# A graph layer and a gated mixture of experts on one core: in slots without gathers, the first half of layer 2 is issued ahead of the first half of layer 3

### What is the reference?

```python
def _L0_gnn_ref(Xe, src, dst, W_dis):
    q = Xe @ W_dis.T * 0.25
    E = jnp.sum(q[src] * q[dst], axis=-1)          # one number per edge, 100000 edges
    aij, rij = jax.nn.relu(E), jax.nn.relu(-E)
    A_sum = segment_sum(aij, dst); R_sum = segment_sum(rij, dst)
    XeA_sum = segment_sum(Xe[src] * aij[:, None], dst)
    return (XeA_sum + Xe * R_sum[:, None]) / (A_sum + R_sum + 0.01)[:, None]

def _L0_ffn_ref(x, ...):                            # 8 experts, all of width 256
    w = jax.nn.softmax(mean(x, axis=0) @ Wr + br)
    h = relu(_bn(einsum('bfd,edh->bfeh', x, W1) + b1, ...))    # layer 1
    h = relu(_bn(einsum('bfeh,ehk->bfek', h, W2) + b2, ...))   # layer 2
    y = einsum('bfeh,ehd->bfed', h, Wo) + bo                   # layer 3
    return einsum('bfed,fe->bfd', y, w)

x = x + _L0_gnn_ref(_layernorm(x), src, dst, W_dis)            # 6250 rows of 256
x = x + _L0_ffn_ref(_layernorm(x)[None], ...)[0]
```

### What does the change do?

In a slot without a batch of gathers, TensorE's list has `layer_2(*two, 0)` before `layer_3(*three_, 0)` instead of after it. In the other slots its order stays. The lists of the other engines stay.

```diff
                     if slot < NE * NG and e == 1:
                         biases(slot // NE, 0)
+                    if k is None and two:
+                        layer_2(*two, 0)
                     if three_:
                         layer_3(*three_, 0)
-                    if two:
-                        layer_2(*two, 0)
                     if k is not None:
+                        if two:
+                            layer_2(*two, 0)
                         messages(k, 2)
                     if two:
                         layer_2(*two, 1)
```

### What did one profiled run look like?

The page is one execution under the profiler, slowest core; times in us unless marked ns, Lnnn a source line. Parts: engine busy times, 40 slices in busy tenths (PEclk is TensorE's granted clock), DMA queues, the critical chain, the costliest instruction groups (busy, mean ns, idle before and its releaser), DMA issues.

```text
span 1564.8 us, 29664 instructions
## 1 busy us (share of the span) xinstructions
PE 1403.7 (90%) x8986; PEld 1300.2 (83%) x8986; DVE 1201.5 (77%) x3231; ACT 1061.9 (68%) x2176; POOL 922.7 (59%) x941
## 2 busy tenths in 40 slices
PE   1492568999999999999999999999999999999997
PEld 1382447889989898989999998989898999898896
DVE  7872367788888888888888888888888887665654
ACT  2330346778787787777787777777787777676675
POOL 7402777777777777777777777777777771000000
PEclk9555689999999999999999999999999999999999
DMA  5854556677767677766667677767676674443443
GB/s 187 283 182 147 132 163 207 205 226 223 228 208 237 211 226 225 222 218 213 216 212 236 200 229 226 220 207 238 201 228 213 202 246 122 132 135 111 132 122 111
DMA packets 172657, 308.32 MB, mean 197 GB/s; under 512 B 40698, under 2 KB 73270, under 8 KB 172502
## 3 DMA queue, kind: packets, MB, share of 16 engines
q1 hardware_dynamic: 128582, 176.99, 35.5%
q0 software_dynamic: 43920, 129.43, 28.1%
HBM read 285.68 MB, written 20.64 MB: 196 GB/s over the span
## 4 chain that ended last, share of the span: by engine, by line
PE 64%; DVE 10%; ACT 7%; issue 6%; POOL 3%; DMA 1%; DVEq 0%; SPq 0%; ACTq 0%; POOLq 0%
PE bank L820 17%; PE bank L825 9%; PE bank L827 9%; PE bank L826 9%; PE bank L869 5%; PE bank L870 5%; PE bank L871 5%; POOL rows L794 3%; ACT rows L972 2%; ACT h_f L989 2%; DVE acc L1217 2%; PE bank L889 1%; PE bank L810 1%; DVE e_sc L1098 1%; DVE acc L1121 1%
## 5 line engine op out<-in xcount | busy, mean ns | idle before, releaser
L794 POOL DMA_INDIRECT rows<-xn_table,step x880 | 868.7, 987 | 292.1 <-issue 269.2
L972 ACT ACTIVATE rows<-rows 128x256 f32<-128x256 f32 x880 | 396.0, 500 | 181.5 <-DVE rows L1100 181.5
L820 PE MATMUL bank<-rows,hot 128*128 128x258 f32 x1760 | 468.8, 391 | 17.7 <-issue 17.4
L989 ACT ACTIVATE h_f<-bank,bn_c,bn_s 128x384 f32<-128x384 f32 (+1 forms) x544 | 352.7, 648 | 160.9 <-PE bank L827 156.8
L820 PEld LDWEIGHTS bank<-rows,hot 128*128 128x128 f32 x1760 | 329.3, 194 | 58.1 <-issue 27.6
L869 PE MATMUL bank<-wh,h_hi 128*128 128x256 f32 x784 | 245.1, 313 | 20.2 <-issue 15.8
L1195 DVE TENSOR_TENSOR h_lo<-h_f,h_hi 128x384 fp32r<-128x384 f32 (+1 forms) x272 | 148.0, 545 | 119.9 <-ACT h_hi L996 99.0
L870 PE MATMUL bank<-wh,h_lo 128*128 128x256 f32 x784 | 220.8, 282 | 0.0
L871 PE MATMUL bank<-wl,h_hi 128*128 128x256 f32 x784 | 218.7, 279 | 0.0
L1121 DVE TENSOR_TENSOR acc<-acc,bank 128x258 f32 x440 | 183.8, 418 | 43.7 <-PE bank L820 40.9
L1200 DVE TENSOR_TENSOR h_lo<-h_f,h_hi 128x384 fp32r<-128x384 f32 (+1 forms) x272 | 146.1, 538 | 74.3 <-ACT h_hi L1002 73.9
(11 more groups left out here) (164 smaller groups left out, 1952.2 us busy)
## 6 DMA issues: line engine op xcount, KB each, us to landing
wl<-wl_rows SPq DMA_DIRECT2D x408, 256.0 KB, 3.7
hot_t<-dst_rows SPq DMA_DIRECT2D x110, 256.0 KB, 5.0
rows<-xn_table,step POOLq DMA_INDIRECT x880
xn_table<-xnq POOLq DMA_DIRECT2D x6, 1088.0 KB, 5.8
x_tile<-in_x SPq DMA_DIRECT2D x6, 1024.0 KB, 8.5
wl_rows<-wls SPq DMA_DIRECT2D x24, 256.0 KB, 3.9
xt_f<-xn_table SPq DMA_DIRECT2D x15, 384.0 KB
xg<-in_x SPq DMA_DIRECT2D x15, 384.0 KB
```

Source lines behind the costliest of these rows:

```text
L794: pool.indirect_dma_start(out=rows[:, r, s, :], out_offset=None, in_=table_ap, in_offset=bass.IndirectOffsetOnAxis(ap=step[:, r, s:s + 1], ...
L820: mm = M(prod[s % 2][:, 0:MW], hot[:, s, h, :], rows[:, k % RING, s * H + h, 0:MW], start=(h == 0), stop=(h == H - 1))
L972: A(rows[:, r, s, 0:D], rows[:, r, s, 0:D], ACT.Copy, scale=rows[:, r, s, D:D + 1]).then_inc(msg_ready, 1)
L989: A(h_f[:, m, 0:T], zed[m][:, 0:T], ACT.Relu, bias=bn_c[:, layer, 2 * e + m:2 * e + m + 1], scale=bn_s[:, layer, 2 * e + m:2 * e + m + 1]) ...
```

### What were the times without the change?

| | before |
|---|---|
| median of 3 runs | 1564.51 us (1563.45 to 1565.48) |
| profiled execution: its own time | 1566.6 us |
| profiled execution: span of the trace | 1564.8 us |
| TensorE busy with matmuls | 1403.7 us (90%) |
| VectorE busy | 1201.5 us (77%) |
| ScalarE busy | 1061.9 us (68%) |
| GpSimd busy | 922.7 us (59%) |
| TensorE's share of the chain that ended last | 64% |

### Faster or slower?

Run time went down by 1.1%.

The kernel takes 1547.07 us (median of 5 runs, 1545.49 to 1547.53) against 1563.45 us (1562.72 to 1565.48) measured beside it: a ratio of 0.9892, 95% interval 0.9878 to 0.9905, or 16.4 us less.

A forecast was written before the change was run, and what follows sets the result against it. TensorE was taken to set the pace in slots without gathers. Of 18.9 us of waits about 15 would go, less 4 taken off, leaving about 11: 1564.5 - 11 = 1553.5 us, range 1549.0 to 1558.5 us.

The forecast's parts named there:

- TensorE sets the pace there and loses its time ahead of layer 3: Slots without gathers: TensorE busy 46.00 of 50 us, with 17 waits of 14.9 us and two of 4.0 us before layer 3.
- the "issue" waits are really waits for the adding up: Ahead of layer 3's first half: TensorE idles 0.96 us for VectorE's adding up of the gated result, though the profile says "issue".
- I take off 4: Deduction of 4 us from about 15: last slot keeps its wait, some waits may lie in gather slots, ScalarE's detours show.
- ScalarE's detours: The next group's square root, for one, should show as longer waits ahead of layer 1; part of the 4 us deducted.
- The longer ones shrink by 1.04 us: Waits ahead of layer 3 up to 1.04 us vanish; those up to 1.6 and 2.0 us shrink by that much.
- The way to the other side: ScalarE empties layer 2's bank 0.2 us late in 34 slots, old waits return: about 1571 us; chance of over 0.2% slower 0.03.

### Why was the prediction right in its cause and too small?

The forecast was 11 us less, 1553.5 us; the kernel took 1547.07 us, 16.4 us less.

The main cause: in slots without gathers TensorE stood waiting ahead of the first half of layer 3 until VectorE had added up the result of the pair before, and it now does the first half of layer 2 in that time. Shown from two sides. With that wait taken away by two more banks and the order left as it was, the kernel took 1541.3 us. With the new order but the wait moved ahead of layer 2, where nothing covers it, it took 1557.0 us, against 1547.1 us for the change and 1563.5 to 1564.0 us for the kernel before.

- **That TensorE sets the pace there and loses its time ahead of layer 3** was right: 18.9 us of recorded waits, all in slots without gathers, became 3.4 us.
- **That the "issue" waits are really waits for the adding up** was right: two more banks took them away, from 18.9 to 0.6 us; and where the wait was moved ahead of layer 2, the profile itself named VectorE's adding up.
- **The step that failed is "I take off 4"**: from about 15 us of waits that would vanish, 4 us were taken off (for the last slot, for waits in slots with gathers, and for detours of ScalarE, such as the next group's square root), which left 11 us. The recorded waits of all kinds in fact fell by 15.1 us (19.7 to 4.6), as the sum before the deduction had it. Of the 19 waits ahead of layer 3 none lay in a slot with gathers. The last slot did keep 1.7 us. The 19 waits of the kernel before were three of 0.94 to 0.96 us, six of 1.08 to 1.55, eight of 0.55 to 0.60 and two of 1.99. Worked out wait by wait (each less the half put ahead of it: 1.04 us, 0.72 us where the group has two blocks, nothing in the last slot), covering alone would take 14.3 of the 18.9 us, an estimate; so less than 1 us had to come off the 15. ScalarE's detours, forecast as longer waits ahead of layer 1, cost 0.4 us net: the 0.8 us ahead of layer 1 went, and 1.2 us came ahead of layer 2 in the slots behind the exponential.
- **"The longer ones shrink by 1.04 us" missed a second mechanism.** The order also gives layer 2's first half to ScalarE earlier. In the slots with the square root, its table load started 5.46 instead of 7.48 us into the slot, and the following slot lost 0.22 us instead of 1.70. The new order with the wait uncovered kept 7.0 us of the gain (6.6 us by the traces, about 0.5 of them the clock at the end); moving only the square root in the old order brought 3.4 us. This is another cut through the same gain and is not to be added to it: most of what the hand-over shortens would have been covered anyway. Of the recorded waits ahead of layer 3, 15.5 us went, so beyond the 14.3 us that covering alone would take it added about 1.2 us, an estimate.
- **A term was missing: a recorded wait is shorter than what it costs.** In the slot read for the prediction the wait was recorded as 0.96 us, but layer 3's first matmul started 1.29 us behind the last one of layer 1, where 0.17 us is usual: a loss of 1.12 us. The record of a matmul (0.34 us) reaches beyond the start of the next one, and the wait is counted from its end. With 0.16 us for each, 22 waits before and 7 after, that is 2.4 us; with the 15.1 us it makes the 17.5 us by which these slots grew shorter. That it comes out so closely is in part luck: smaller losses that are not in this sum (the matmul behind a wait is followed after 0.20 instead of 0.12 us, the last matmuls of the kernel before ran at the lower clock, layer 2 starts late in the slots named below) are some 4 us on either side and about cancel. The Trainium skill (Perfetto Trace Analysis, Tensor Engine Instruction) says that the profiler estimates a matmul's end from its size; no run here shows the true end.
- **The way to the other side** (ScalarE late in emptying the bank that layer 2 needs) is real but small. The three new waits ahead of layer 2 behind the exponential are of this kind (released by ScalarE's taking of layer 1 out of its bank; 0.56 us each from start to start, 1.7 us in all). In six slots of two blocks, layer 2's first half starts 0.31 to 0.33 us behind layer 1 instead of 0.12; the layer 1 half that covers ScalarE is shorter there. That is about 1.2 us. In the ordinary slots of three blocks the 1.05 us suffice. Together it is about 3 us, against the 6.8 us (34 slots of 0.2 us) and the old waits on top that this way had been given.

### What carries over to other kernels?

When one engine waits ahead of a step for a result that the next step in its list doesn't need, exchanging the two covers the wait with work and adds none; ask what the step that moved ahead then waits for itself (here about 3 us, for ScalarE), and what it releases elsewhere (here that alone, with the wait left uncovered, brought 7.0 us). The wait can also be taken away at its root with a second buffer: here two idle banks in the old order gave more, a ratio of 0.9852 (0.9836 to 0.9869) against 0.9892 (0.9878 to 0.9905) for the change, each against the kernel before. When summing what a covering step can hide, go wait by wait: the deduction made by feel was over 3 us too large here. The Trainium skill (Perfetto Trace Analysis, Optimization Strategy) says that the same gap coming back on the engine that should be full can mean too few buffers; these runs agree, with 1541.3 us for the two more banks.

### What did the runs show of the hardware that was not expected?

A wait ahead of a matmul cost 1.12 us where the profile recorded 0.96 us, so sums of idle time on TensorE are too low; distances from start to start show the loss. The waits named "issue" ahead of layer 3 were waits for VectorE: with two more banks all 17 were gone, and once the wait stood ahead of another instruction, 12.0 us of the same waiting were put down to VectorE's line. ScalarE's square root with its table load held the engine for 1.41 us (1420.76 to 1422.17 us), and the relu that followed it needed no load of its own. TensorE's granted clock fell to the 1.2 GHz level inside the last half of layer 3 of the kernel before (0.54 from 1560.00 to 1561.30 us), after two waits of 1.99 us in the last 10 us; in the kernel with only the square root moved it was 0.50 in that half (1554.00 to 1556.25 us); in the changed kernel, after waits of 1.00 and 1.73 us, it stayed at 1.00 up to the last matmul.
